# Constant TensorE passes in the edge rounds of an attention loop, regrouped ScalarE and VectorE steps, and a reordered expert epilogue

### What does this kernel compute?

```python
# layer 0: normalise; gated decay attention with an MLP, and a ternary FFN beside it
xn = _layernorm(x)
x = x + _L0_attn_ref(xn, ...) + _L0_ffn_ref(xn, ...)
# layer 1: gated linear attention, and softmax attention with an expert FFN beside it
xn = _layernorm(x)
x = x + _L1_attn_ref(xn, ...) + _L1_ffn_ref(xn, ...)
...
# _L0_ffn_ref, its last two matrices: done in the second half of the kernel
h = gelu(tlin(h, h2_w, h2_s)); return tlin(h, w3_w, w3_s)
# _L1_attn_ref (GLA, 4 heads)
gk = log_sigmoid(x @ gk_w1 @ gk_w2 + gk_b2) / 16
o = inter_chunk + intra_chunk
rms = sqrt(mean(o * o) + EPS); o = o / rms * g_norm_w * g * sigmoid(g); return o @ Wo
# _L1_ffn_ref (16 heads of 8, then one of 4 experts for each token)
probs = softmax(q @ k.T * scale); x = layer_norm(src + (probs @ v) @ Wo + bo)
expert = floor(x @ router_w + router_b) mod 4
return layer_norm(x + relu(x @ W1[expert] + b1) @ W2[expert] + b2)
```

### Which lines change?

There are three parts. In the layer 1 pipeline, five 128x128 by 512 passes on constant weights are put behind every second pair in rounds -2, -1, 13, 14 and 15; they write a PSUM bank that nothing reads then. In all rounds some steps are moved: the three ScalarE steps on the gate logarithm lie behind pairs 0, 1 and 2 and no longer all behind pair 0; the copy of the GLA output out of PSUM is made by VectorE directly behind pair 21, the squares are taken by ScalarE from that copy behind pair 24, where the gate product now also lies; and the indirect stores of the sorted rows move from pair 27 to pair 31. In the expert stage VectorE writes the rows of a group after it began the next group, and GpSimd takes the root of group k + 1 before it stores group k.

```diff
 QK_ROWS = SPLIT_ROWS + 1
+WARM, WARM_AT = 5, range(0, 32, 2)
 OUT_OF = {"F0": 4, "F": 3, "A0": 2, "A1": 1, "B": 1, "B2": 0, "C": 0, "A1r": 0, "C2": -1}
...
     put(1, "C2", "pv", STEPS - 1)
+    put(1, "A1", "gzexp")
     put(2, "C2", "ao", HPG - 1)
+    put(2, "A1", "gzln")
     put(2, "B2", "vcopy", 1)
...
     put(3, "A1r", "r1_st")
+    put(4, "C2", "aoT", HPG - 1)
     put(4, "A1", "gz2")
-    put(4, "C2", "aoT", HPG - 1)
     put(4, "B2", "m_st", 1)
...
     put(26, "C2", "slot")
-    put(27, "C2", "scatter")
     put(9, "C2", "r1_ld")
+    put(14, "A1", "A", 0)
     put(14, "A0", "front2")
-    put(14, "A1", "A", 0)
     put(15, "A1", "A", 2)
...
     put(22, "F0", "g1_ld")
-    put(22, "A1", "ocopy", 0)
-    put(22, "A1", "gate")
-    put(23, "A1", "ocopy", 1)
+    put(21, "A1", "ocopy", 0)
+    put(21, "A1", "ocopy", 1)
+    put(24, "A1", "osquare", 0)
+    put(24, "A1", "osquare", 1)
+    put(24, "A1", "gate")
     put(24, "A1", "O2")
...
     put(31, "A1", "r1b")
+    put(31, "C2", "scatter")
     for n, p in enumerate(H2_AT):
         put(p, "F", "h2", n)
+    for p in WARM_AT:
+        put(p, "idle", "warm")
     order = []
...
         def live(r):
-            return [step for step in order if 0 <= r + OUT_OF[step[0]] < BATCH]
+            few = r in (-2, -1) or BATCH - 3 <= r < BATCH
+            return [step for step in order if (few if step[0] == "idle" else 0 <= r + OUT_OF[step[0]] < BATCH)]
 
...
                     filled = S.get(stage + "_filled")
-                    if kind == "h2":
+                    if kind == "warm" and not looped:
+                        if add > 0:
+                            pe.wait_ge(S["x1"], BATCH)
+                        for n in range(WARM):
+                            nc.tensor.matmul(psum[:, FFN[0] if add > 0 else PV, :], w_block(f_hi, n), f_hi[:, 0:BANK], start=True, stop=True)
+                    elif kind == "h2":
                         c = i // 2
...
                         nc.scalar.activation(z_log[:, :], bank("gz"), ACT.Abs, bias=col("gk_b2")).then_inc(S["z_abs"], 1)
+                    elif kind == "gzexp":
                         act.wait_ge(S["z_abs"], upto(stage, 1, 1))
                         nc.scalar.activation(z_log[:, :], z_log[:, :], ACT.Exp, scale=-1.0).then_inc(S["z_exp"], 1)
+                    elif kind == "gzln":
                         act.wait_ge(S["z_exp"], upto(stage, 1, 1))
...
                         nc.scalar.copy(kgT[:, :, :], bank("kT").rearrange("p (t d) -> p t d", t=TILES)).then_inc(S["kgT"], 1)
-                    elif kind == "ocopy":
-                        turn_on(f"O{i}")
-                        act.wait_ge(S["o_n"], upto(stage, 1, 0))
-                        o = bank(f"O{i}").rearrange("p (t d) -> p t d", t=2)
-                        nc.scalar.activation(o_n[:, 2 * i:2 * i + 2, :], o, ACT.Square).then_inc(S["o_square"], 1)
+                    elif kind == "osquare":
+                        act.wait_ge(S["o_ready"], upto(stage, 2, i + 1))
+                        act.wait_ge(S["A1_filled"], upto(stage, len(uses["A1"]), uses["A1"].index("oT1") + 1 - len(uses["A1"])))
+                        nc.scalar.activation(o_n[:, 2 * i:2 * i + 2, :], o_sb[:, 2 * i:2 * i + 2, :], ACT.Square).then_inc(S["o_square"], 1)
                     elif kind == "oT":
...
                     elif kind == "ocopy":
-                        dve.wait_ge(S["o_square"], upto(stage, 2, i + 1))
+                        turn_on(f"O{i}")
                         nc.vector.tensor_copy(o_sb[:, 2 * i:2 * i + 2, :],
...
                     elif kind == "O2":
-                        dve.wait_ge(S["o_ready"], upto(stage, 2, 2))
+                        dve.wait_ge(S["o_square"], upto(stage, 2, 2))
                         nc.vector.tensor_reduce(o_ms[:, 0, :], o_n[:, :, :].rearrange("p t (h d) -> p (t h) d", d=GDV), AX.X,
...
             def end(k):
-                x = xt[k % XB]
                 dve.wait_ge(S["y"], k + 1)
...
                     dve.wait_ge(S[f"out_out{k % 2}"], 16 * TILES * (k // 2))
-                nc.vector.tensor_copy(token[:, k % 2, :], x[:, :, 2 * P]).then_inc(S["token"], 1)
+                nc.vector.tensor_copy(token[:, k % 2, :], xt[k % XB][:, :, 2 * P]).then_inc(S["token"], 1)
                 dve.wait_ge(S["mv"], k + 1)
...
                 ins.then_inc(S["scaled"], 1)
+
+            def write(k):
+                x = xt[k % XB]
                 dve.wait_ge(S["scaled"], k + 1)
...
                 begin(k)
+                if k:
+                    write(k - 1)
             end(GROUPS - 1)
+            write(GROUPS - 1)
 
...
         def _(pool):
-            for k in range(GROUPS):
+            def root(k):
                 pool.wait_ge(S["mv"], k + 1)
...
                 pool.wait_ge(S["rs_step"], k + 1)
+                pool.wait_ge(S["out"], k)
                 nc.gpsimd.tensor_tensor(rs[:, 1, :], rs[:, 0, :], minus_half[:, 0:TILES], ALU.pow).then_inc(S["rs"], 1)
+
+            root(0)
+            for k in range(GROUPS):
+                if k + 1 < GROUPS:
+                    root(k + 1)
                 pool.wait_ge(S["token"], k + 1)
```

### What does the profiler show before the change?

The page is one execution under the profiler, slowest core; times in us unless marked ns, Lnnn a source line. Parts: engine busy times, 40 slices in busy tenths (PEclk is TensorE's granted clock), DMA queues, the critical chain, the costliest instruction groups (busy, mean ns, idle before and its releaser), DMA issues. The chain is left out here.

```text
span 2946.9 us, 44459 instructions
## 1 busy us (share of the span) xinstructions
PE 2449.9 (83%) x14254; PEld 1682.9 (57%) x14254; DVE 1962.4 (67%) x3710; ACT 1340.6 (45%) x1914; POOL 589.1 (20%) x630
## 2 busy tenths in 40 slices
PE   3999999999998058788888888888888888887485
PEld 3788888888887045455544455445444454442474
DVE  3888888888885205667766676767766676651365
ACT  1444444444443013365555555555656555544232
POOL 0211211211111000112122221212121212211265
PEclk9999999999998576799999999999999997765698
DMA  2121121121121332244223432343233412210562
GB/s 76 36 76 43 39 75 43 39 75 43 39 71 40 101 101 86 78 116 120 74 77 107 125 93 65 92 125 105 68 95 107 125 51 62 76 41 15 182 196 81
DMA packets 158731, 240.02 MB, mean 81 GB/s; under 512 B 21080, under 2 KB 116905, under 8 KB 150064
## 3 DMA queue, kind: packets, MB, share of 16 engines
q1 hardware_dynamic: 153136, 226.23, 25.5%
q0 software_dynamic: 5504, 12.63, 1.2%
HBM read 145.38 MB, written 94.95 MB: 82 GB/s over the span
## 5 line engine op out<-in xcount | busy, mean ns | idle before, releaser
L1485 DVE TENSOR_REDUCE c_row_max<-b_psum 128x2 f32<-128x1024 f32 x512 | 624.8, 1220 | 384.4 <-PE b_psum L1200 381.9
L1334 ACT ACTIVATE c_prob<-b_psum 128x1024 f32<-128x1024 f32 x512 | 525.1, 1026 | 429.0 <-PE b_psum L1218 420.1
L1218 PE MATMUL b_psum<-c_cq,c_ck 25*128 25x512 f32 x1024 | 278.5, 540 | 133.8 <-ACT c_prob L1334 128.5
L1200 PE MATMUL b_psum<-c_bk,c_bq 24*128 24x512 f32 x1024 | 281.2, 545 | 53.1 <-DVE c_row_max L1485 42.2
L1228 PE MATMUL b_psum<-c_prob,c_v_aug 128*32 128x512 f32 x2048 | 313.0, 688 | 0.1
L1218 PEld LDWEIGHTS b_psum<-c_cq,c_ck 25*128 25x128 f32 x1024 | 102.3, 196 | 325.3 <-ACT c_prob L1334 236.9
L315 PE MATMUL a_psum<-a_yT_hi,a_w_hi 128*128 128x512 f32 x512 | 205.9, 402 | 7.0 <-issue 4.7
L315 PE MATMUL a_psum<-a_yT_hi,a_w_lo 128*128 128x512 f32 x512 | 202.7, 396 | 0.0
L315 PE MATMUL a_psum<-a_yT_lo,a_w_hi 128*128 128x512 f32 x512 | 202.6, 396 | 0.0
L1090 PE MATMUL b_psum<-c_g_hi,b_f_hi 128*128 128x512 f32 x256 | 121.1, 473 | 67.8 <-DMA c_g_lo<-g_scratch 63.3
L464 DVE TENSOR_TENSOR_SCAN a_st_sb<-a_decay,a_kv_sb 128x512 f32<-128x512 f32 x128 | 156.8, 1225 | 4.4
(11 more groups left out here) (300 smaller groups left out, 5563.0 us busy)
## 6 DMA issues: line engine op xcount, KB each, us to landing
g_scratch<-a_g_hi SPq DMA_DIRECT2D x16, 1024.0 KB, 4.0
g_scratch<-a_g_lo SPq DMA_DIRECT2D x16, 1024.0 KB, 6.9
c_g_hi<-g_scratch SPq DMA_DIRECT2D x16, 1024.0 KB
c_g_lo<-g_scratch SPq DMA_DIRECT2D x16, 1024.0 KB
stack_scratch<-c_qk_hi SPq DMA_DIRECT2D x256, 64.0 KB, 1.6
d_wt<-expert_scratch SPq DMA_DIRECT2D x19, 834.0 KB
c_bq<-stack_scratch SPq DMA_DIRECT2D x128, 96.0 KB
c_bk<-stack_scratch SPq DMA_DIRECT2D x128, 96.0 KB
```

The costliest lines, as they stand in the source:

```text
L1200: mm = nc.tensor.matmul(psum[:, MAX + x, :], bq[r, j, cut(t)], bk[r, j, :], start=True, stop=True)
L1218: mm = nc.tensor.matmul(psum[:, SCORE + x, :], ck[r, j, cut(kb)], cq[r, j, :], start=True, stop=True)
L1334: nc.scalar.activation(prob[:, i % 4, :, :], psum[:, SCORE:SCORE + 2, :], ACT.Exp, scale=DH1 ** -0.5).then_inc(S["exp"], 1)
L1485: nc.vector.tensor_reduce(row_max[:, t, at:at + 3:2], psum[:, MAX:MAX + 2, :], AX.X, ALU.max).then_inc(S["row_max"], 1)
```

### How fast was the old version?

| what | value |
|---|---|
| time, median of 3 | 2942.77 us (2938.26 to 2957.74) |
| the profiled execution's own time, span | 2948.69 us, 2946.9 us |
| TensorE busy | 2449.9 us, 83% |
| VectorE, ScalarE, GpSimd busy | 1962.4, 1340.6, 589.1 us |
| granted TensorE clock, 0 to 920 us (layer 0) | 1.00 |
| granted clock, 1410 to 1540 us (loop rounds) | 0.95 |
| granted clock, 2580 to 2660 us, 2660 to 2740 us | 0.63, 0.59 |
| exponentials (line 1334) from 1500 to 2200 us | 236 |
| TensorE waits for exponentials in that stretch, times | 57.0 us, 58 |
| VectorE maximum, ScalarE exponential, mean of one | 1220 ns, 1026 ns |
| dense 512-column passes in a row, start to start | 0.43 us at half clock (1046.15, 1046.57), 0.23 us at full clock (1051.43, 1051.66) |
| indirect stores of the expert stage (line 1921), one | 0.98 us |

### Did it help?

Faster: a run takes 3.5% less time than it did.

The kernel takes 2844.73 us (median of 4 runs, 2838.78 to 2849.79) against 2947.09 us before (median of 4 runs, 2938.26 to 2957.74): a ratio of 0.965, 95% interval 0.9611 to 0.969. The span of the profiled execution falls from 2946.9 to 2848.0 us, by 98.9 us.

A forecast was written before the change was run, and what follows sets the result against it. It took a GpSimd-VectorE ring to bound the expert stage and the score-exponential ring at lower clock the late rounds; 23 + 27 + 13 = 63 us of gain gave 2880 us, range 2845 to 2918 us.

The forecast's parts named there:

- The failed step: Loop rounds: moved steps shift ScalarE work off the exponentials next to the gelu and the tanh, 1 us for some 13 rounds.
- 27 us in rounds 13 to 15 from the constant passes: Late rounds: the clock rises for most but not all of the score and exponential ring, gaining 27 us.
- 20 us in round 15 and some 25 us in rounds 13 and 14: Late rounds: full-clock gains, about 1 us per pair with a probability product and roughly 0.3 us per other pair.
- mostly inside the wait for the exponential: Late rounds: five added passes cost 1.2 us in every second pair at full clock, mostly covered by the exponential wait.
- The rival of a clock that stays low: Passes at half clock cost some 75 us against 36 us won, giving 2982 us; slower by over 1% had chance 0.04.
- zero in the early rounds: Rounds -2 and -1: passes delay the q/k products by some us and win as much back, zero net.
- 23 us in the expert stage: Expert stage: taking the root one group ahead covers GpSimd's 2.11 us wait, gaining 1.3 us for each of 18 groups.
- the floor of 6.3 us: Expert stage: least time a group takes once the wait for scaled rows is covered, against 8.37 us between first stores.
- the landing wait: Expert stage: landing waits of the stores should keep part of the gain, so 1.3 us a group was taken.

### Why was the prediction wrong?

The prediction was 2880 us with a range of 2845 to 2918 us; the kernel took 2844.73 us. It forecast 63 us of gain; the medians differ by 102 us and the profiled spans by 98.9 us. The direction was right. That the time lies just outside the range hides the size of the errors: the loop gave 60 us more than forecast, the expert stage 17 us and the late rounds 5 us less. (A round is one pass of the layer 1 pipeline over 32 pairs, a pair one score product with its exponential; full rounds are those of the loop, with all stages.)

**The main cause: two small changes of order in the full rounds.** With only the masked scores put ahead of the normalised rows behind pair 14, and the three ScalarE steps on the gate logarithm spread over pairs 0, 1 and 2 (with two steps swapped behind pair 4), the kernel took 2864.24 us against 2940.76 us, 76.5 us less (ratio 0.9721, interval 0.9663 to 0.9778). The whole change gained 102 us. A full round falls from 95.54 us to 89.16 us with these two, and to 89.02 us with the whole change.

**The failed step: 1 us for each of 13 rounds, 13 us, from the moved steps.** Rounds 1 to 12 gave 73.2 us, 6.1 us a round. The step looked at ScalarE work near the gelu and the tanh, and passed over two places where the timeline shows a wait that ends last.

The first is behind pair 0. The next fences are parts of timelines (start us, us, engine, line, instruction, idle before and its end); here ScalarE and TensorE's next score in the kernel before:

```profile
1775.48 1.02 ACT L1334 ACTIVATE c_prob<-b_psum 128x1024 f32<-128x1024 f32 x1 [4.15 <-PE b_psum L1218]
1776.52 0.59 ACT L1330 ACTIVATE c_m_sb<-b_psum 8x512 fp32r<-8x512 f32 x1
1777.22 0.69 ACT L1287 ACTIVATE c_z_log<-b_psum,b_cols 128x512 f32<-128x512 f32 x1
1777.94 0.63 ACT L1289 ACTIVATE c_z_log<-c_z_log 128x512 f32<-128x512 f32 x1
1778.60 0.63 ACT L1291 ACTIVATE c_z_log<-c_z_log 128x512 f32<-128x512 f32 x1
1779.14 1.00 ACT L1334 ACTIVATE c_prob<-b_psum 128x1024 f32<-128x1024 f32 x1
...
1780.20 0.50 PE L1218 MATMUL b_psum<-c_cq,c_ck 25*128 25x512 f32 x2 [1.58 <-ACT c_prob L1334]
```

And after:

```profile
1748.66 1.02 ACT L1348 ACTIVATE c_prob<-b_psum 128x1024 f32<-128x1024 f32 x1 [2.62 <-PE b_psum L1231]
...
1750.99 1.02 ACT L1348 ACTIVATE c_prob<-b_psum 128x1024 f32<-128x1024 f32 x1
...
1752.06 0.50 PE L1231 MATMUL b_psum<-c_cq,c_ck 25*128 25x512 f32 x2 [0.26 <-ACT c_prob L1348]
```

The second exponential started 3.66 us after the first. Two of the four steps in between can come after it; TensorE waited 1.58 us for it here before the next score. After the change the distance is 2.33 us, the wait 0.26 us, and the lower clock that followed behind pairs 2 and 3 (3.4 us of a round) is gone.

The second is behind pair 14. In the kernel before, VectorE, GpSimd and TensorE:

```profile
1719.48 1.47 POOL L1592 TENSOR_TENSOR c_h_blk<-c_states,c_h_scale 128x768 f32<-128x768 f32 x1 [1.04 <-DVE c_states L1452]
...
1720.46 2.24 DVE L1386 TENSOR_SCALAR c_xn<-c_x,c_mv,c_rs 128x128 f32<-128x128 f32 x4
...
1720.91 1.19 POOL L1619 TENSOR_TENSOR c_xnb<-c_pay,b_rows 128x512 f32<-128x512 f32 x1
...
1722.62 1.28 DVE L1457 TENSOR_TENSOR c_a_sb<-b_psum,b_causal 128x512 f32<-128x512 f32 x2
...
1724.05 1.16 PE L1150 MATMUL b_psum<-c_qg,c_kg 32*128 32x128 f32 x16 [1.95 <-DVE c_a_sb L1457]
```

And after:

```profile
1699.58 1.29 DVE L1471 TENSOR_TENSOR c_a_sb<-b_psum,b_causal 128x512 f32<-128x512 f32 x2
...
1699.85 1.19 POOL L1633 TENSOR_TENSOR c_xnb<-c_pay,b_rows 128x512 f32<-128x512 f32 x1
...
1700.79 1.11 DVE L1400 TENSOR_SCALAR c_xn<-c_x,c_mv,c_rs 128x128 f32<-128x128 f32 x4
...
1701.02 1.16 PE L1163 MATMUL b_psum<-c_qg,c_kg 32*128 32x128 f32 x16
```

TensorE's next products wait for the masked scores, 1.95 us. Before, these stood behind four row scalings, which took 2.24 us beside GpSimd. Now they come first, the scalings take 1.11 us, TensorE does not wait, and pair 15 falls from 6.51 to 4.55 us. How much of these 1.96 us is the order and how much the slower scaling was not separated.

**The rest of a round: in part the lower clock, in part not explained.** With these two changes alone a round gets 6.4 us shorter. Pairs 0 and 15, with the two waits, give 3.3 us of it. Pairs 2, 3 and 31 give 1.9 us: 6.4 us less of them run at the lower clock, at which a dense pass takes 0.43 us instead of 0.23 us. That the clock brings these 1.9 us is an inference: no run held the clock and removed the waits. Pair 29 gives another 1.15 us, and there the clock is no answer, since the kernel before had no lower clock on it. Here it is in the kernel before, and then in the run with only the logarithm steps spread (and the swap behind pair 4):

```profile
1861.47 0.66 PE L1175 MATMUL b_psum<-b_ident,c_o_n 128*128 128x128 f32 x4
...
1863.69 0.58 ACT L1322 COPY c_o_f<-b_psum 128x512 f32<-128x512 f32 x1 [2.39 <-remote]
```

```profile
1847.27 0.66 PE L1177 MATMUL b_psum<-b_ident,c_o_n 128*128 128x128 f32 x4
...
1847.97 0.58 ACT L1326 COPY c_o_f<-b_psum 128x512 f32<-128x512 f32 x1 [0.87 <-PE b_psum L1177]
```

TensorE starts the same products at the same distances (within 0.02 us), but ScalarE's copy of their result starts 2.2 us behind them instead of 0.7 us, in each of rounds 2 to 11, and the pair takes 3.91 us instead of 2.41 us. What held the result back is in no row, and the cause stays open.

**The steps that the prediction did weigh, the squares, the gate and the stores, gave nothing.** Moved alone they left the time at a ratio of 0.9989 (0.9959 to 1.0019): pair 24 fell by 2.8 us, pairs 15, 26 and 28 grew by 4.8 us together, and a round had 17.45 us at the lower clock instead of 13.65 us.

**Right in sum, not in its parts: 27 us in rounds 13 to 15 from the constant passes.** These rounds gave 22.3 us with the whole change, 26.5 us with the passes alone (265.7 to 239.2 us, clock 0.68 to 0.94), and 18.1 us with the passes on top of the moved steps (261.5 to 243.4 us). The working had 20 us in round 15 and some 25 us in rounds 13 and 14, and took 27 us of the 45 us. Rounds 13 and 14 gave 18.9 us; round 15 gave 3.5 us. Here it is up to its last exponential, before and after (us, busy time of each engine, granted clock, DMA share, GB/s):

```profile
2643.42:2710.60 67.18, 55.73 (x222) 17.62 (x226) 9.46 (x45) 34.80 (x37) 10.91 (x12) 0.59 0.09 28
```

```profile
2554.18:2617.90 63.72, 60.64 (x302) 28.23 (x306) 9.45 (x45) 34.74 (x37) 15.08 (x17) 0.89 0.13 39
```

The pairs with a probability product did fall from 2.59 to 1.62 us. But the passes did not lie mostly inside the wait for the exponential, as the prediction had it: pairs with five passes behind them grew, two of them from 1.91 to 2.17 us. So that the sum came near is partly luck. The rival of a clock that stays low did not come about: the stretch of round -1 that had 0.51 now has 0.96. The Trainium skill, page "TensorE: Matmul & The Clock Gate", section "What's actually happening", has the throttled state as the default that activity releases; the traces agree: from 1000 to 1020 us in the kernel before, where TensorE ran nothing, the clock was 0.50, and every record has one of two levels, 0.50 or 1.00.

**Nearly right: zero in the early rounds.** Round 1 starts 2.8 us later. The first maximum of round -1 starts 8.0 us later, since passes stand before the q/k products; round -1 gives that back (90.8 instead of 100.1 us), and round 0, which has no passes, takes 4.1 us longer. Kernels without the passes reach round 1 between 1291.9 and 1302.6 us, so 2.8 us is no more than they differ among themselves.

**Too much: 23 us in the expert stage.** It gave 6.0 us (166.7 to 160.7 us). The wait for the scaled rows went away as forecast, and in 10 of 18 groups the distance from power to power is 6.45 to 6.8 us, near the floor of 6.3 us that the prediction had. In the other 8 it is 8.5 to 10.5 us. Six of these follow a wait of VectorE for landing stores, 3.6 to 5.7 us each: the token numbers of a group go into a buffer that stores two groups back still read. Two follow a wait of VectorE of 3.2 us for TensorE's products. At the end, two groups' stores now stand behind the last power, which costs 3.4 us. The prediction named the landing wait and gave it too little. Why some stores land late was not tried.

### What carries over to other kernels?

Before weighing a change of order by the engine that it names, go through one steady round pair by pair, and for each pair that is longer than its neighbours ask which in-order engine did work ahead of the step that the next pair needs; two such places, 1.3 and 2.0 us a round, brought 76.5 us here, together with what got shorter elsewhere in the round. Judge a moved step by the whole round and not by its own pair: with the squares, the gate and the stores moved alone, pair 24 fell by 2.8 us and the round by 0.4 us, because other pairs grew. Check too how far the same loop differs from round to round in one trace, here 92.5 to 98.1 us, before a difference of one or two us is given a cause. A step taken out of a ring shows the next one, here the landing of the stores that free a buffer.

### What did the runs show of the hardware?

- A VectorE row scaling of 128x128 floats takes about 340 ns, and up to 1233 ns beside GpSimd work. In the kernel before, 14 of the 64 scalings of these rows took 574 to 649 ns and 13 took 1220 to 1233 ns. The longest of the four above starts at 1720.96 us and the next at 1722.11 us, just as GpSimd's 1.19 us product (1720.91) ends. The Trainium skill, page "SBUF — State Buffer", section "Who interferes with whom", says that VectorE in a mode with two ports and GpSimd contend for a shared port pair: the one that issues first has it for the whole instruction, and the other fully blocks. The trace before agrees, though no row shows in which mode the scalings ran. After the change the longest is 349 ns, and there one scaling or two in each full round begin before the same GpSimd product has ended (1700.79 us against 1701.04 us) and take about 340 ns all the same.
- In the kernel before, the lower clock falls on the same pairs (2 and 3, 24 and 25, 31) in each of rounds 3 to 11. With the logarithm steps apart alone it left pairs 2, 3 and 31 and appeared for 3.41 us at pair 15, which no step of that run touches. With the constant passes alone, which leave the loop's steps as they were, it falls on other pairs from round to round, and rounds take 92.5 to 98.1 us.
- After the change, indirect stores of the expert stage landed 2.4 us after their issue in the median and 5.8 us at most.
